# Loading 64 rows of the down weights once, and copying them on chip

## The chip, the cores and the metric

The kernel runs on one core of a Trainium2 chip. The time is the device time of one execution in microseconds. Five engines run their own instruction streams and meet at semaphores: TensorE (PE), VectorE (DVE), ScalarE (ACT), GpSimd (POOL) and SyncE (SP), which issues most of the DMA transfers.

## The reference, cut to what matters

Two transformer layers on 2048 tokens of 512 values. The part that the change touches is the expert layer of the first: a router picks 4 of 16 experts for each token, and one shared expert takes all tokens.

```python
topk_w = topk_w / (topk_w.sum(axis=-1, keepdims=True) + 1e-20)
combine = jnp.zeros((T, E), x.dtype).at[jnp.arange(T)[:, None], topk_idx].add(topk_w)
def step(acc, xs):
    gu_w, d_w, c = xs                      # gu_w (384, 512), d_w (512, 192)
    gu = x @ gu_w.T
    g, u = jnp.split(gu, 2, axis=1)
    y = jax.nn.silu(g) * u @ d_w.T
    return (acc + c[:, None] * y, None)
routed, _ = jax.lax.scan(step, jnp.zeros_like(x), (gate_up_proj, down_proj, combine.T))
shared = jax.nn.silu(x @ shared_gate_w.T) * (x @ shared_up_w.T) @ shared_down_w.T
```

## The kernel before

All products are made in three parts to keep fp32 accuracy: each operand `a` is split into `a_hi` (a rounded copy, made by ScalarE) and `a_lo = a - a_hi` (made by VectorE or GpSimd), and TensorE adds `hi*hi + hi*lo + lo*hi`.

The expert stage works on tiles of 256 token rows that share one expert: 8 tiles of the shared expert, whose weights stay where they are, and then 47 routed ones. A tile is two halves of 128 rows; step `k` of the code is one half, `q = k % 2`. Tiles alternate between two slots `p` of weights. For each routed tile SyncE (`load_weights`, L503 to L518) loads `gu_raw` and `dn_raw` for the expert that a table names, GpSimd gathers the tile's rows into `xr` by indirect DMA (L713), and SyncE stores the two halves of the result, `yo`, to `Ys` (L523).

The down weights of an expert are 192 rows of 512 values. Rows 0 to 127 fill `dn_raw[:, p, 0]`. The remaining 64 rows stand twice in `dn_raw[:, p, 1]`, in partitions 0 to 63 and in 64 to 127 (`FR` is 64, `FH` 96): TensorE multiplies the last 64 hidden values of both halves of a tile there side by side, each with its own group of 64 partitions. In L1700 the rows `FR*r` to `FR*(r+1)` serve half `r`:

```python
for n, (h_, d_) in enumerate(((h_hi, dn_hi), (h_hi, dn_lo), (h_lo, dn_hi))):
    for r in range(2):
        rows = slice(FR * r, FR * (r + 1))
        ins = pe.matmul(pD[:, r], h_[rows, 2], d_[rows, wp, 1], start=False, stop=n == 2)
```

The order on each engine is written out by hand and fixed. For a step of odd `k`, by engine:

- ScalarE: `x_hi` of the next half (L897), `h_hi` of the half before (L909), then the down weights of the next tile, `dn_hi` (L891), then `sg`, the silu of this half's gate (L903). For even `k` there is `gu_hi` (L885) in the place of `dn_hi`, and the two copies `yo` (L919) at the end.
- VectorE: `x_lo` (L1295), `h_lo` (L1310), the gated product `hh` (L1302 for `q` 0, L1304 and L1305 for `q` 1), and for odd `k` the down weights' `dn_lo` (L1318).
- TensorE: it turns the next half's rows (`x_turn`, L1669) and the half before's `hh` (`h_turn`, L1683, L1685), then gate and up of this half (`product3`, L1528 to L1530), then the down product of the half before (`down`, L1693 to L1700).
- GpSimd: the gathers, and `gu_lo` (L693). It makes `dn_lo` only for the first two slots, ahead of the stage.

The wait of `dn_hi` and `gu_hi` for their weights counts the DMAs of a tile, 16 a DMA (`weights_loaded`).

Of the kernel before, what the change touches and what calls it, by code (L numbers as in the profile page):

```python
# [16 lines left out]
F32 = mybir.dt.float32  # L17
# [5 lines left out]
ALU = mybir.AluOpType  # L23
ACT = mybir.ActivationFunctionType
AX = mybir.AxisListType

P = 128
# [14 lines left out]
FH = FI // 2  # L42
FR = FI - P
# [52 lines left out]
def done(n, credit=2):  # L96


    return n + 1 + credit
# [18 lines left out]
def build(nc, x, ctx, ctxT, Wi, bi, Wf, bf, ln_scale, router_wT, e_bias, gate_upT, downT,  # L118
          w_gateT, w_upT, w_downT, out):
    with ExitStack() as stack:  # L120
        def sem(name):
            return stack.enter_context(nc.semaphore(name))
# [118 lines left out]
        dn_raw = a3("dn_raw", [P, 2, 2, E])  # L241
        gu_hi = a3("gu_hi", [P, 2, KC, 2 * FI], F32R)
        gu_lo = a3("gu_lo", [P, 2, KC, 2 * FI], F32R)
        dn_hi = a3("dn_hi", [P, 2, 2, E], F32R)
        dn_lo = a3("dn_lo", [P, 2, 2, E], F32R)
# [73 lines left out]
        ew_loaded = [sem(f"ew_loaded{p}") for p in range(2)]  # L319
        row_gathered = [[sem(f"row_gathered{p}{q}") for q in range(2)] for p in range(2)]  # L320
        gw_hi, gw_lo, dw_hi, dw_lo = sem("gw_hi"), sem("gw_lo"), sem("dw_hi"), sem("dw_lo")
# [44 lines left out]
        def place(t):  # L366

            return t // CPB, t % CPB, t % 2
# [49 lines left out]
        def weights_loaded(i, m):  # L418

            skipped = 0 if isinstance(i, int) and 2 * i + m < 2 else SHARED_T // 2 - 1  # L420
            return 80 * (i + m // 2 + 1 - skipped)

# [30 lines left out]
        def _(sp):  # L455
# [24 lines left out]
            for t in range(NT):  # L480
                b, c, p = place(t)
                if c % 2 == 0:
                    m = t // 2 % 2
# [20 lines left out]
            def load_weights(i, m, e=None):  # L504
                p, n = m % 2, 2 * i + m
                if not isinstance(i, int):
                    n = sp.snap(n)
                for s in (gw_hi, gw_lo, dw_hi, dw_lo):
                    sp.wait_ge(s, done(n - 2))
                sp.sem_inc(sp_note, 1)  # L510
                if e is None:
                    e = sp.value_load(etab[0:1, bass.ds(n, 1)], min_val=0, max_val=NE)
                sp.dma_start(gu_raw[:, p], gate_upT[bass.ds(e, 1)].rearrange("o p k f -> p (o k) f")).then_inc(ew_loaded[p], 16)
                down = downT[bass.ds(e, 1)].rearrange("o p j f -> p (o j) f")
                sp.dma_start(dn_raw[0:FH, p, 0], down[:, 0]).then_inc(ew_loaded[p], 16)
                sp.dma_start(dn_raw[FH:P, p, 0], down[0:P - FH, 1]).then_inc(ew_loaded[p], 16)
                sp.dma_start(dn_raw[0:FR, p, 1], down[P - FH:, 1]).then_inc(ew_loaded[p], 16)
                sp.dma_start(dn_raw[FR:P, p, 1], down[P - FH:, 1]).then_inc(ew_loaded[p], 16)  # L518

            def store_half(i, k):  # L520
                u, q = 4 * i + k, k % 2
                sp.wait_ge(y_e, done(u))
                sp.dma_start(Ys[bass.ds((u - 2 * SHARED_T) * P, P), :], yo[:, q]).then_inc(ys_written[q], 16)  # L523

            load_weights(0, 0, e=0)
            load_weights(0, 1, e=0)

            sp.wait_ge(xn2_ready, NT)
            sp.dma_start(Xt.rearrange("(t p) f -> p t f", p=P), xn2[:, :, :]).then_inc(shared_stored, 16)
            sp.wait_ge(shared_stored, 16)  # L530
            sp.wait_ge(etab_ready, 1)
            load_weights(S_LOOPS - 1, 4)
            for m in (3, 4):
                load_weights(S_LOOPS, m)
# [54 lines left out]
        def _(pool):  # L589
            for s in (gw_lo, dw_lo, fw_lo, fh_lo_ready, y_added):  # L590
                pool.sem_inc(s, 2)
            steps = Steps(pool, pool_step)
# [102 lines left out]
            def dn_split(n):  # L695
                p = n % 2
                pool.wait_ge(dw_hi, done(n))
                pool.tensor_tensor(dn_lo[:, p], dn_raw[:, p], dn_hi[:, p].bitcast(F32), ALU.subtract).then_inc(dw_lo, 1)

            for m in range(2):  # L700
                gu_split(m)
                dn_split(m)
# [75 lines left out]
        def _(act):  # L778
# [4 lines left out]
            steps = Steps(act, act_step)  # L783
# [97 lines left out]
            def gu_split(i, m):  # L881
                p, n = m % 2, 2 * i + m
                act.wait_ge(ew_loaded[p], weights_loaded(i, m))
                act.wait_ge(gu_e, done(2 * n - 3, 3))
                act.activation(gu_hi[:, p], gu_raw[:, p], ACT.Copy).then_inc(gw_hi, 1)  # L885

            def dn_split(i, m):
                p, n = m % 2, 2 * i + m
                act.wait_ge(ew_loaded[p], weights_loaded(i, m))
                act.wait_ge(dn_e, done(2 * n - 3, 3))  # L890
                act.activation(dn_hi[:, p], dn_raw[:, p], ACT.Copy).then_inc(dw_hi, 1)  # L891

            def x_split(i, k):
                u, q = 4 * i + k, k % 2
# [32 lines left out]
            def step(i, k, looped, routed, stored):  # L927
                if looped or 4 * i + k + 1 < HALVES:
                    x_split(i, k + 1)
                h_split(i, k - 1)  # L930
                if not stored:
                    for t in hots(4 * i + k - 1):
                        tokens_of(t)
                if routed and k % 2 == 1 and (looped or 2 * i + (k + 1) // 2 < ETILES) and not kept(i, (k + 1) // 2):
                    dn_split(i, (k + 1) // 2)
                if routed and k % 2 == 0 and (looped or 2 * i + (k + 2) // 2 < ETILES):
                    gu_split(i, (k + 2) // 2)
                silu(i, k)
                if k % 2 == 0:
                    y_keep(i, k - 2, stored)  # L940
                    y_keep(i, k - 1, stored)
# [3 lines left out]
            for m in range(2):  # L945
                gu_split(0, m)
                dn_split(0, m)
# [91 lines left out]
        def _(dve):  # L1039
# [3 lines left out]
            steps = Steps(dve, dve_step)  # L1043
# [14 lines left out]
            def stats_of(t):  # L1058
                steps(dve.bn_stats(stats[:, t, :], X[:, t, :]))
                return dve.bn_aggr(mv[:, t, :], stats[:, t, :])  # L1060

            def normed(dst, t):
                return dve.tensor_scalar(dst, X[:, t, :], mv[:, t, 0:1], rstd[:, t:t + 1], ALU.subtract, ALU.mult)
# [4 lines left out]
            for b in range(B):  # L1068
                dve.wait_ge(x_loaded[b], 16)
                for i in range(CPB):  # L1070
                    ins = stats_of(CPB * b + i)
# [6 lines left out]
                for i in range(CPB):  # L1078
                    ins = normed(qn[:, b % 2, i, :], CPB * b + i)
# [17 lines left out]
            for c in range(CPB):  # L1097
                ins = dve.tensor_scalar(DG[:, c, :], ident[:, :], dec[:, c:c + 1], None, ALU.mult)
# [216 lines left out]
            def dn_split(i, m):  # L1315
                p, n = m % 2, 2 * i + m
                dve.wait_ge(dw_hi, done(n))
                dve.tensor_tensor(dn_lo[:, p], dn_raw[:, p], dn_hi[:, p].bitcast(F32), ALU.subtract).then_inc(dw_lo, 1)  # L1318

            def ahead(u):  # L1320
                if u == 1:
# [28 lines left out]
            def step(i, k, looped, routed, unrolled=False):  # L1350
                if looped or 4 * i + k + 1 < HALVES:
                    x_split(i, k + 1)
                h_split(i, k - 1)
                if unrolled:
                    ahead(4 * i + k)
                gate(i, k)
                if routed and k % 2 == 1 and (looped or 2 * i + (k + 1) // 2 < ETILES) and not kept(i, (k + 1) // 2):
                    dn_split(i, (k + 1) // 2)
# [107 lines left out]
            for t in range(NT):  # L1466
                ins = dve.bn_aggr(mv[:, t, :], stats[:, t, :])
# [369 lines left out]
```

## Time and profile before

| | us |
|---|---|
| median of 3 runs | 1483.0 |
| lowest, highest | 1480.04, 1487.82 |
| the profiled execution | 1483.12 |
| its span in the trace | 1481.4 |

The trace times every instruction of one execution from the span's start. The profile's rows name the line, the engine, the tiles written and read, and how long an engine stood idle ahead of an instruction and for whom. "busy" of neighbours overlaps where the engine takes up the next one before the last has drained, so the starts say more than the durations. The mean granted clock of TensorE over the span was 0.919 of full speed.

### The profile page before, as it was taken

Reading aid. Unit: us, or ns where it says so; the run is one execution under the profiler, and the core shown is the slowest. Engines: PE = TensorE matmul, PEld = TensorE weight load, DVE = VectorE, ACT = ScalarE, POOL = GpSimd, SP = SyncE. Lnnn points to the kernel's source line nnn. Section 1 sums busy time; section 2 is a strip of 40 time slices with the busy share of each in tenths; the row PEclk is TensorE's granted clock in tenths of the full one; section 3 lists DMA queues with packets and bytes.
Section 4 is the critical chain, followed back from the end, with each engine's and each line's share of the span. In section 5 each row is a group of like instructions: output and inputs, shape, how many; then the busy total and the mean of one; then the engine's idle time right before and its main releaser. Section 6 shows DMA issues by size and latency. Waiting matters only on the chain.

```text
span 1481.4 us, 22169 instructions
## 1 busy us (share of the span) xinstructions
PE 1253.0 (85%) x7384; PEld 1035.7 (70%) x7384; DVE 709.5 (48%) x1228; ACT 577.0 (39%) x1010; POOL 661.7 (45%) x416
## 2 busy tenths in 40 slices
PE   5546627887999999999953778799999999999998
PEld 2236617766788878888742556688888888888886
DVE  5369996395444444444437997442222222222222
ACT  1446622434576666677642433231211122121111
POOL 0089923324666766576637772122323132231311
PEclk9878975699999999999985888899999999999999
DMA  7088620321799998898957561201101010100002
GB/s 240 21 253 245 182 72 1 114 72 50 227 290 299 292 284 274 285 289 270 274 190 225 158 198 42 85 1 43 39 5 43 0 42 0 42 0 0 0 29 86
DMA packets 90437, 194.96 MB, mean 132 GB/s; under 512 B 13200, under 2 KB 29584, under 8 KB 90384
## 3 DMA queue, kind: packets, MB, share of 16 engines
q1 hardware_dynamic: 77744, 152.83, 32.0%
q0 software_dynamic: 12640, 41.43, 9.6%
q8 instruction: 32, 0.52, 0.1%
q14 instruction: 21, 0.17, 0.0%
HBM read 160.67 MB, written 33.55 MB: 131 GB/s over the span
## 4 chain that ended last, share of the span: by engine, by line
PE 60%; DVE 7%; DMA 4%; POOL 4%; issue 3%; ACT 1%; SPq 1%; DVEq 0%; ACTq 0%; POOLq 0%
PE pB L1528 9%; PE pB L1529 8%; PE pB L1530 8%; PE pA L1528 4%; PE pA L1529 4%; PE pA L1530 4%; PE pA L1669 3%; DMA xr<-Xt,rowtok 3%; POOL G L741 2%; PE pD L1700 2%; DVE X L1382 2%; PE pD L1530 2%; PE pC L1530 2%; PE pC L1529 2%; PE pD L1529 2%
## 5 line engine op out<-in xcount | busy, mean ns | idle before, releaser
L767 POOL TENSOR_TENSOR fh_lo<-fh,fh_hi 128x512 fp32r<-128x512 f32 x64 | 81.6, 1297 | 400.0 <-ACT fh_hi L1021 400.0
L693 POOL TENSOR_TENSOR gu_lo<-gu_raw,gu_hi 128x1536 fp32r<-128x1536 f32 x49 | 171.1, 3493 | 136.4 <-ACT gu_hi L885 136.4
L1487 DVE TENSOR_TENSOR fh<-fsg,pB 128x512 f32<-128x512 f32 x64 | 44.0, 688 | 321.6 <-ACT fsg L1017 321.6
L1017 ACT ACTIVATE fsg<-pA 128x512 f32<-128x512 f32 x64 | 38.4, 600 | 404.7 <-PE pB L1530 404.7
L1528 PE MATMUL pB<-gu_hi,x_hi 128*128 128x384 f32 x440 | 161.5, 367 | 4.2 <-DVE x_lo L1295 4.2
L1529 PE MATMUL pB<-gu_lo,x_hi 128*128 128x384 f32 x440 | 151.4, 344 | 0.0
L1530 PE MATMUL pB<-gu_hi,x_lo 128*128 128x384 f32 x440 | 151.3, 344 | 0.0
L1295 DVE TENSOR_TENSOR x_lo<-pA,x_hi 128x512 fp32r<-128x512 f32 x110 | 75.8, 690 | 131.2 <-ACT x_hi L897 131.1
L713 POOL DMA_INDIRECT xr<-Xt,rowtok x94 | 97.4, 1037 | 21.2 <-issue 16.9
L1528 PE MATMUL pA<-f_hi,w_hi 128*128 128x512 f32 x256 | 100.4, 392 | 0.0
L1529 PE MATMUL pA<-f_lo,w_hi 128*128 128x512 f32 x256 | 100.1, 391 | 0.0
L1530 PE MATMUL pA<-f_hi,w_lo 128*128 128x512 f32 x256 | 100.0, 391 | 0.0
L1529 PE MATMUL pB<-f_lo,w_hi 128*128 128x512 f32 x256 | 99.6, 389 | 0.0
L1528 PE MATMUL pB<-f_hi,w_hi 128*128 128x512 f32 x256 | 99.6, 389 | 0.0
L1530 PE MATMUL pB<-f_hi,w_lo 128*128 128x512 f32 x256 | 99.6, 389 | 0.0
L897 ACT ACTIVATE x_hi<-pA 128x512 fp32r<-128x512 f32 x110 | 66.1, 602 | 71.5 <-PE pA L1669 70.3
L1528 PEld LDWEIGHTS pB<-gu_hi,x_hi 128*128 128x128 f32 x440 | 86.0, 196 | 5.8 <-DVE x_lo L1295 4.6
L741 POOL DMA_INDIRECT G<-Ys,slot x64 | 71.8, 1121 | 37.3 <-issue 18.4
L1529 PEld LDWEIGHTS pB<-gu_lo,x_hi 128*128 128x128 f32 x440 | 86.0, 195 | 0.0
L1530 PEld LDWEIGHTS pB<-gu_hi,x_lo 128*128 128x128 f32 x440 | 85.4, 194 | 0.0
L885 ACT ACTIVATE gu_hi<-gu_raw 128x1536 fp32r<-128x1536 f32 x49 | 72.9, 1488 | 28.6 <-DMA dn_raw<-downT 25.4
L919 ACT ACTIVATE yo<-pD 128x512 f32<-128x512 f32 x110 | 59.8, 595 | 56.7 <-PE pD L1700 56.4
(279 smaller groups left out, 3094.5 us busy)
## 6 DMA issues: line engine op xcount, KB each, us to landing
gu_raw<-gate_upT SPq DMA_DIRECT2D x49, 768.0 KB
Ys<-yo SPq DMA_DIRECT2D x94, 256.0 KB, 4.7
Mb<-M_dram SPq DMA_DIRECT2D x8, 2048.0 KB, 11.9
dn_raw<-downT SPq DMA_DIRECT2D x98, 128.0 KB
dn_raw<-downT SPq DMA_DIRECT2D x49, 192.0 KB
X<-x SPq DMA_DIRECT2D x4, 1024.0 KB, 12.1
ctxTb<-ctxT SPq DMA_DIRECT2D x4, 1024.0 KB, 13.3
cx<-ctx SPq DMA_DIRECT2D x16, 256.0 KB, 6.2
```

Of the source, the lines that this page charges most:

```text
L693: pool.tensor_tensor(gu_lo[:, p], gu_raw[:, p], gu_hi[:, p].bitcast(F32), ALU.subtract).then_inc(gw_lo, 1)
L713: pool.indirect_dma_start(out=xr[:, p, q, :], out_offset=None, in_=Xt, in_offset=bass.IndirectOffsetOnAxis(ap=rowtok[:, r:r + 1], axis=0)) ...
L741: pool.indirect_dma_start(out=G[:, i, k, :], out_offset=None, in_=Ys, in_offset=bass.IndirectOffsetOnAxis(ap=slot[:, t, k:k + 1], axis=0)) ...
L767: pool.tensor_tensor(fh_lo[:, k % 2, j], fh[:, j], fh_hi[:, k % 2, j].bitcast(F32), ALU.subtract).then_inc(fh_lo_ready, 1)
L885: act.activation(gu_hi[:, p], gu_raw[:, p], ACT.Copy).then_inc(gw_hi, 1)
L897: act.activation(flat(x_hi[:, q]), pA[:, q], ACT.Copy).then_inc(x_hi_e, 1)
L919: act.activation(yo[:, q], pD[:, q], ACT.Copy).then_inc(y_e, 1)
L1295: dve.tensor_tensor(flat(x_lo[:, q]), pA[:, q], flat(x_hi[:, q]).bitcast(F32), ALU.subtract).then_inc(x_lo_e, 1)
L1528: pe.matmul(out_, ah, bh, start=c == 0, stop=False)
L1529: pe.matmul(out_, ah, bl, start=False, stop=False)
L1530: ins = pe.matmul(out_, al, bh, start=False, stop=c == n - 1)
L1669: ins = pe.transpose(pA[:, q, c * P:(c + 1) * P], rows[:, c * P:(c + 1) * P], ident[:, :])
```

## The change

The fourth DMA of the down weights, which loads the same 64 rows a second time, is taken out. In its place ScalarE and VectorE (GpSimd for the first two tiles) write their halves of these rows to both groups of partitions, and read them from partitions 0 to 63 of `dn_raw` for both. What was one instruction on 128 partitions and 1024 columns becomes one on 128 x 512 and two on 64 x 512. The count of the wait goes from 80 to 64. On GpSimd each of the three waits for the one before, and the two splits are waited for.

```diff
--- before.py
+++ after.py
@@ -418,7 +418,7 @@
         def weights_loaded(i, m):
 
             skipped = 0 if isinstance(i, int) and 2 * i + m < 2 else SHARED_T // 2 - 1
-            return 80 * (i + m // 2 + 1 - skipped)
+            return 64 * (i + m // 2 + 1 - skipped)
 
 
 
@@ -515,7 +515,6 @@
                 sp.dma_start(dn_raw[0:FH, p, 0], down[:, 0]).then_inc(ew_loaded[p], 16)
                 sp.dma_start(dn_raw[FH:P, p, 0], down[0:P - FH, 1]).then_inc(ew_loaded[p], 16)
                 sp.dma_start(dn_raw[0:FR, p, 1], down[P - FH:, 1]).then_inc(ew_loaded[p], 16)
-                sp.dma_start(dn_raw[FR:P, p, 1], down[P - FH:, 1]).then_inc(ew_loaded[p], 16)
 
             def store_half(i, k):
                 u, q = 4 * i + k, k % 2
@@ -695,7 +694,13 @@
             def dn_split(n):
                 p = n % 2
                 pool.wait_ge(dw_hi, done(n))
-                pool.tensor_tensor(dn_lo[:, p], dn_raw[:, p], dn_hi[:, p].bitcast(F32), ALU.subtract).then_inc(dw_lo, 1)
+                steps(pool.tensor_tensor(dn_lo[:, p, 0], dn_raw[:, p, 0], dn_hi[:, p, 0].bitcast(F32), ALU.subtract))
+                for r in range(2):
+                    ins = pool.tensor_tensor(dn_lo[FR * r:FR * (r + 1), p, 1], dn_raw[0:FR, p, 1], dn_hi[0:FR, p, 1].bitcast(F32), ALU.subtract)
+                    if r == 0:
+                        steps(ins)
+                ins.then_inc(dw_lo, 1)
+                pool.wait_ge(dw_lo, done(n))
 
             for m in range(2):
                 gu_split(m)
@@ -888,7 +893,9 @@
                 p, n = m % 2, 2 * i + m
                 act.wait_ge(ew_loaded[p], weights_loaded(i, m))
                 act.wait_ge(dn_e, done(2 * n - 3, 3))
-                act.activation(dn_hi[:, p], dn_raw[:, p], ACT.Copy).then_inc(dw_hi, 1)
+                act.activation(dn_hi[:, p, 0], dn_raw[:, p, 0], ACT.Copy)
+                act.activation(dn_hi[0:FR, p, 1], dn_raw[0:FR, p, 1], ACT.Copy)
+                act.activation(dn_hi[FR:P, p, 1], dn_raw[0:FR, p, 1], ACT.Copy).then_inc(dw_hi, 1)
 
             def x_split(i, k):
                 u, q = 4 * i + k, k % 2
@@ -1315,7 +1322,10 @@
             def dn_split(i, m):
                 p, n = m % 2, 2 * i + m
                 dve.wait_ge(dw_hi, done(n))
-                dve.tensor_tensor(dn_lo[:, p], dn_raw[:, p], dn_hi[:, p].bitcast(F32), ALU.subtract).then_inc(dw_lo, 1)
+                dve.tensor_tensor(dn_lo[:, p, 0], dn_raw[:, p, 0], dn_hi[:, p, 0].bitcast(F32), ALU.subtract)
+                for r in range(2):
+                    ins = dve.tensor_tensor(dn_lo[FR * r:FR * (r + 1), p, 1], dn_raw[0:FR, p, 1], dn_hi[0:FR, p, 1].bitcast(F32), ALU.subtract)
+                ins.then_inc(dw_lo, 1)
 
             def ahead(u):
                 if u == 1:
```

What stands on ScalarE in the loop over routed tiles, around the down weights of slot 0, before:

```order
L919 ACTIVATE yo<-pD 128x512 [waits ys_written1,y_added,dn_e]
L895 REGISTER_ALU
L897 ACTIVATE x_hi<-pA 128x512 [waits gu_e,xT_e]
L909 ACTIVATE h_hi<-pC 128x128 [waits dn_e,hT_e]
L891 ACTIVATE dn_hi<-dn_raw 128x1024 [waits dn_e,ew_loaded0]
L903 ACTIVATE sg<-pB 128x192 [waits hh_e,gu_e]
```

and in the changed kernel:

```order
L926 ACTIVATE yo<-pD 128x512 [waits ys_written1,y_added,dn_e]
L902 REGISTER_ALU
L904 ACTIVATE x_hi<-pA 128x512 [waits gu_e,xT_e]
L916 ACTIVATE h_hi<-pC 128x128 [waits dn_e,hT_e]
L896 ACTIVATE dn_hi<-dn_raw 128x512 [waits dn_e,ew_loaded0]
L897 ACTIVATE dn_hi<-dn_raw 64x512
L898 ACTIVATE dn_hi<-dn_raw 64x512
L910 ACTIVATE sg<-pB 128x192 [waits hh_e,gu_e]
```

The one copy ahead of `sg` has become three, and only the first waits for a semaphore; nothing else has moved.

VectorE in the same loop, same place in the tile, before:

```order
L1295 TENSOR_TENSOR x_lo<-pA,x_hi 128x512 [waits x_hi_e]
L1310 TENSOR_TENSOR h_lo<-pC,h_hi 128x128 [waits h_hi_e]
L1304 TENSOR_TENSOR hh<-sg,pB 128x64 [waits hT_e,sg_e]
L1305 TENSOR_TENSOR hh<-sg,pB 128x128
L1318 TENSOR_TENSOR dn_lo<-dn_raw,dn_hi 128x1024 [waits dw_hi]
L1295 TENSOR_TENSOR x_lo<-pA,x_hi 128x512 [waits x_hi_e]
L1310 TENSOR_TENSOR h_lo<-pC,h_hi 128x256 [waits h_hi_e]
L1302 TENSOR_TENSOR hh<-sg,pB 128x192 [waits hT_e,sg_e]
```

and in the changed kernel:

```order
L1302 TENSOR_TENSOR x_lo<-pA,x_hi 128x512 [waits x_hi_e]
L1317 TENSOR_TENSOR h_lo<-pC,h_hi 128x128 [waits h_hi_e]
L1311 TENSOR_TENSOR hh<-sg,pB 128x64 [waits hT_e,sg_e]
L1312 TENSOR_TENSOR hh<-sg,pB 128x128
L1325 TENSOR_TENSOR dn_lo<-dn_raw,dn_hi 128x512 [waits dw_hi]
L1327 TENSOR_TENSOR dn_lo<-dn_raw,dn_hi 64x512 x2
L1302 TENSOR_TENSOR x_lo<-pA,x_hi 128x512 [waits x_hi_e]
L1317 TENSOR_TENSOR h_lo<-pC,h_hi 128x256 [waits h_hi_e]
L1309 TENSOR_TENSOR hh<-sg,pB 128x192 [waits hT_e,sg_e]
```

The subtraction `dn_lo` is now three instructions that stand between the second part of `hh` and the next `x_lo` and `h_lo`.

## Rows read from the trace of the kernel before

**Rows 1.** Busy time of each engine by stretch; (x) are instructions; granted clock, DMA share, GB/s

```profile
300.00:310.00 10.00, 8.79 (x66) 7.14 (x65) 9.59 (x21) 3.20 (x9) 2.75 (x3) 1.00 0.00 0
444.00:752.00 308.00, 297.16 (x1724) 252.26 (x1723) 138.52 (x294) 206.03 (x369) 205.66 (x109) 0.99 0.92 285
...
555.00:560.00 5.00, 5.00 (x21) 4.75 (x21) 1.51 (x5) 2.09 (x5) 4.41 (x3) 0.66 0.85 223
```

**Rows 2.** Timeline of ScalarE, starts of `dn_hi`; columns: start us, duration us, engine, line

```profile
385.18 1.09 ACT L891 ACTIVATE dn_hi<-dn_raw 128x1024 fp32r<-128x1024 f32 x1
...
393.16 1.08 ACT L891 ACTIVATE dn_hi<-dn_raw 128x1024 fp32r<-128x1024 f32 x1
...
441.26 1.08 ACT L891 ACTIVATE dn_hi<-dn_raw 128x1024 fp32r<-128x1024 f32 x1
...
751.04 1.06 ACT L891 ACTIVATE dn_hi<-dn_raw 128x1024 fp32r<-128x1024 f32 x1
```

**Rows 3.** Waits, 386 to 752 us: us in total, times, longest

```profile
ACT gu_hi L885 <- DMA dn_raw<-downT: 25.4, 20, 3.1
...
PE pA L1669 <- DMA xr<-Xt,rowtok: 10.8, 8, 3.3
```

**Rows 4.** Timeline of ScalarE in one tile

```profile
612.44 1.09 ACT L919 ACTIVATE yo<-pD 128x512 f32<-128x512 f32 x2 [0.45 <-PE pD L1700]
613.41 0.60 ACT L897 ACTIVATE x_hi<-pA 128x512 fp32r<-128x512 f32 x1
613.89 0.30 ACT L909 ACTIVATE h_hi<-pC 128x128 fp32r<-128x128 f32 x1
614.04 1.08 ACT L891 ACTIVATE dn_hi<-dn_raw 128x1024 fp32r<-128x1024 f32 x1
615.17 0.33 ACT L903 ACTIVATE sg<-pB 128x192 f32<-128x192 f32 x1
```

**Rows 5.** Timeline of VectorE in the same tile

```profile
614.66 0.28 DVE L1310 TENSOR_TENSOR h_lo<-pC,h_hi 128x128 fp32r<-128x128 f32 x1
...
615.67 0.28 DVE L1305 TENSOR_TENSOR hh<-sg,pB 128x128 f32<-128x128 f32 x1
615.87 1.22 DVE L1318 TENSOR_TENSOR dn_lo<-dn_raw,dn_hi 128x1024 fp32r<-128x1024 f32 x1
617.08 0.69 DVE L1295 TENSOR_TENSOR x_lo<-pA,x_hi 128x512 fp32r<-128x512 f32 x1
617.68 0.41 DVE L1310 TENSOR_TENSOR h_lo<-pC,h_hi 128x256 fp32r<-128x256 f32 x1
```

**Rows 6.** Timeline of TensorE in the same tile

```profile
614.99 0.50 PE L1693 MATMUL pD<-dn_hi,h_hi 128*128 128x512 f32 x1
615.33 0.40 PE L1694 MATMUL pD<-dn_lo,h_hi 128*128 128x512 f32 x1
...
616.24 0.27 PE L1683 MATMUL pC<-ident,hh 128*128 128x128 f32 x1
...
618.55 0.39 PE L1693 MATMUL pD<-dn_hi,h_hi 128*128 128x512 f32 x1
618.78 0.40 PE L1694 MATMUL pD<-dn_lo,h_hi 128*128 128x512 f32 x1
```

**Rows 7.** Groups by line and shape over the span: busy us, mean ns of one

```profile
L846 ACT ACTIVATE St<-Sc 32x128 f32<-32x128 f32 x48 | 14.5, 303 | 0.4
L987 ACT ACTIVATE s_hi<-sf 128x512 fp32r<-128x512 f32 x16 | 10.1, 632 | 0.5
...
L1414 DVE TENSOR_TENSOR q_lo<-qf,q_hi 128x512 fp32r<-128x512 f32 x16 | 10.9, 684 | 0.6 <-ACT q_hi L977 0.2
```

**Rows 8.** Timeline of VectorE: two neighbours that write different partitions

```profile
26.47 0.74 DVE L1047 TENSOR_SCALAR IG<-pC,gb 16x512 f32<-16x512 f32 x1 [0.42 <-PE pC L1550]
27.22 0.74 DVE L1048 TENSOR_SCALAR FG<-pC,gb 16x512 f32<-16x512 f32 x1
```

**Rows 9.** Timeline of TensorE: the first gate-and-up product of the stage

```profile
276.70 0.69 PE L1528 MATMUL pB<-gu_hi,x_hi 128*128 128x384 f32 x1 [4.16 <-DVE x_lo L1295]
```

## Prediction, made before the changed kernel ran

> **What bounds the kernel now.** I read the page first, for the busy time of each engine: TensorE is far ahead of the other four over the whole span. The down weights that the change touches are used only in the expert stage, so the rest of the span (the attention ahead of it, the second attention and the wide FFN behind it) is read no further: nothing there reads or writes the changed tiles.
>
> Inside the stage the view by stretches [rows 1] has TensorE busy for 297.2 of 308.0 us between 444 and 752 us, and the DMA engines at 0.92. Two things are thus near their limit, and the timeline must say which one sets the time of a tile. The copy of the down weights is done once per tile on ScalarE, so its starts are a clock of the stage [rows 2]. From 393.16 to 441.26 us there are 6 tiles: 8.02 us each, and TensorE has no gap in them. From the first to the last start, 385.18 to 751.04 us, there are 44 tiles in 365.9 us. 44 x 8.02 are 352.7 us, so 13.2 us were lost. The table of waits [rows 3] says to what: ScalarE waited 25.4 us for the weight loads, and TensorE 10.8 us for gathered rows, eight times, up to 3.3 us. TensorE's own instruction stream sets 8.02 us a tile; the transfers cost 13.2 us on top.
>
> Now one tile on the three engines. ScalarE [rows 4] does, in an unbroken row: two copies of the result (612.44), the input copy (613.41), the small `h_hi` (613.89), the down weights (614.04 to 615.12), and `sg` at 615.17. VectorE [rows 5] follows with the second part of `hh` (615.67, end 615.95), the down weights' low part (615.87 to 617.09), `x_lo` at 617.08 and `h_lo` from 617.68 to 618.09. TensorE [rows 6] turns `hh` at 616.24 and begins the next down product at 618.55. So `hh` is there 0.29 us ahead of its use and `h_lo` 0.46 us ahead. The same group shows what a use costs that has to wait: at 614.99 the down product began 0.05 us after its `h_lo` (614.66 + 0.28), and its successor started 0.34 us later instead of the 0.23 us that lie between the next two. So a wait ends 0.05 us behind the producer, and costs 0.11 us more for the exposed weight load. I take 0.24 us as the true margin of `hh` and 0.41 us as that of `h_lo`.
>
> **The change, part by part.**
>
> *One DMA less.* A tile moves 768 + 192 + 64 + 128 + 128 KB of weights, 512 KB of gathered rows and 512 KB of results, 2304 KB; 128 KB or 5.6% go. One issue on SyncE's queue goes too; nothing waits for that queue's issuing. The most that this can give is the 13.2 us above. It is not additive: see the sum.
>
> *ScalarE: one copy of 128x1024 becomes three of 512 columns.* In before it takes 1.08 us. A copy of 128x512 from SBUF takes 0.632 us [rows 7]. Having 64 partitions instead of 128 does not make it cheaper: the 32-partition copies of 128 columns, `St`, take 0.303 us [rows 7], as does the 128-partition `h_hi` [rows 4]. What counts is when the next one may start. Copies to the same partitions overlap: the two of `yo` and then `x_hi` start at 612.44 and 613.41 [rows 4], 0.97 us for two, though one such copy lasts 0.60. They start 0.49 us apart, 0.11 less than one lasts. Copies that move on to other partitions don't: 48 of `St`, each four to its own group of 32 partitions, fill 14.5 us, 0.302 us for one of 0.303 [rows 7]. The third new copy writes partitions 64 to 127, and `sg` behind it goes back to 0. So from the first start 0.53, then 0.64, then 0.65 us, and `sg` starts 1.82 us behind it. In before it starts 1.13 us behind. It is 0.69 us later, and `hh` with it. The transpose has a quarter of the down product's columns; I take 0.06 us for its exposed load, an estimate from those 0.11. TensorE is late by 0.69 - 0.24 + 0.06: **0.51 us**.
>
> *VectorE: one subtraction becomes three.* The old one lasts 1.22 us, and `x_lo` starts 1.21 us behind its start. A 128x512 subtraction of this kind takes 0.684 us [rows 7], and again does not shrink with the partitions: 16 of them by 512 take 0.74 us [rows 8]. The overlap of neighbours is 0.09 us (`x_lo` at 617.08, `h_lo` at 617.68, with 0.69 us for the first). The rows at 26.47 and 27.22 show the other case: the second writes 32 partitions further and starts 0.75 us behind one of 0.74 us. So the three hold the engine for 0.60 + 0.70 + 0.70 = 2.00 us. Counted from the end of `hh`: the down part starts at -0.08, `x_lo` at 1.92, `h_lo` at 2.52, which ends at 2.93, and TensorE could start at 2.98. Without a wait it would be there at 0.05 + 2.31 + 0.06 = 2.42. The stall is 0.56, with the exposed load **0.67 us**.
>
> These two stalls add: the first shifts both TensorE and VectorE, the second is counted from the shifted `hh`. Both stand in the half of a tile that has no slack; in the other half (input copy, `gu_hi`, `sg`) nothing becomes longer, so it gives nothing back. A tile goes from 8.02 to about 9.20 us, 1.18 more.
>
> The Trainium skill ("VectorE: DVE Perf Modes", section "Two Vector instructions with no wait between them") says that a Vector instruction whose first input or output begins in another 32-partition quadrant than the last one used is held until all earlier ones are finished. The trace agrees where it has such a pair, 0.75 us from start to start behind 0.74 us [rows 8]. By that rule the third subtraction and `x_lo` behind it are held, and the sum is the one above; without it the case is the second rival.
>
> *GpSimd* has the split only for the first two tiles, whose low parts are not needed before TensorE has done two gate-and-up products. I cost it at nothing; if that cover were gone it would cost, once, what VectorE's three instructions cost more, 0.8 us, or a small multiple of that on this engine.
>
> *The start.* Ahead of the first product, ScalarE copies both slots' down weights in one row with `x_hi`, and TensorE stood 4.2 us there for `x_lo` [rows 9]. Each of the two copies goes from 0.98 us (1.08 less the overlap) to 1.82: **1.7 us** together, on the path.
>
> **The sum.** 45 tiles x 1.18 = 53.1 us. The two tiles ahead of them, where TensorE waits anyway, between 0 and 1.2 us each: 1.2 us for both. The start: 1.7 us. Of the 13.2 us lost to transfers, about 11 come back. The DMA engines' work per tile was 0.92 x 8.3 = 7.7 us; less 5.6% it is 7.2 us in a tile of 9.2, a share of 0.78. The 2 us that I leave are for the tail, where 2 MB for the next stage go out ahead of the last gathers. Net 53.1 + 1.2 + 1.7 - 11 = +45.0 us. The profiled execution took 1483.1 us (span 1481.4), the median of the runs is 1483.0. Predicted: **1528 us**.
>
> Bounds: if nothing overlaps between any of the new instructions, 0.10 us more on ScalarE and 0.09 on VectorE, 1.37 us a tile, +9 us. If no transfer stall comes back, +11 us. If all neighbours overlap, see the second rival.
>
> **The rivals.**
>
> 1. *Faster: the loads were what hurt.* If the margins of `hh` and `h_lo` swallowed the longer copies, 5.6% less traffic would take away up to 13.2 us: 1483 - 11 = 1472. For it speaks that ScalarE idles 25 us for the loads [rows 3]. Against it, the margins are 0.24 and 0.41 us, and the additions 0.69 and 0.79 (2.00 - 1.21). It decides in its favour if the additions cost under 0.24 us a tile (11 / 45). 0.06. With an addition near that point it ends within 0.5%: 0.04.
> 2. *The copies overlap whatever partitions they write.* Then `sg` comes 3 x 0.53 = 1.59 us behind the first start, 0.46 later than now; the first stall is 0.28. On VectorE 3 x 0.60 = 1.80 take the place of 2.00, and the second is 0.47. 45 x 0.75 = 33.8, with 1 + 1.2 for the rest and 11 back: +25, **1508**. Against it stand `St` in [rows 7] and the pair in [rows 8]; but they are of other shapes and sources. 0.25.
> 3. *Only one of the two stalls lands*, because `x_hi` and `h_hi` move earlier against TensorE and the three engines settle in another rhythm: 45 x 0.5 to 0.67 less 11, about **1500**. The order on VectorE is fixed, which speaks against it. 0.08.
> 4. *TensorE's clock.* Behind a stall of some 3 us that ended at 554 us the granted clock was 0.66 over 5 us [rows 1], a mean of the levels 1.2 and 2.4 GHz. TensorE did 21 instructions there against 28 that it does in 5 us between 444 and 752 us (1724 / 308 x 5): 7 fewer, or 1.25 us. If the new gaps did that in each tile it would be 45 x 1.25 = +56 us on top, about 1584. But in 300 to 310 us TensorE was busy for 88% at a granted clock of 1.00, and 8.02 / 9.20 is 87%. 0.06.
>
> The likeliest, about 1528, has 0.51.
>
> **How the numbers follow.** The likeliest case spans 1515 to 1540: 1.0 us a tile with all stalls returned, to 1.37 with most. The range runs down through the second and third rival to 1499, and up to 1541; the faster, the unchanged and the clock case are left out, with 0.16, and the third rival's lower edge. No change means within 0.5% (7.4 us), about what a measurement of this kernel can tell. Faster 0.06, same 0.04, slower 0.90.
>
> **What would show it.** Right: three ScalarE instructions for `dn_hi` of about 0.63 us each, with `sg` starting 1.8 us behind the first; three for `dn_lo` of about 0.69, `x_lo` 2.0 us behind the first. TensorE waits for `hh` ahead of the transposes and for `h_lo` ahead of the down product in every tile; starts of `dn_hi` 9.2 us apart; DMA share near 0.78; ScalarE's wait of 25 us for the loads gone; granted clock still 1.00. Wrong: starts 8.0 us apart (first rival), `sg` at 1.6 us (second), only one of the two waits in the table (third), a granted clock under 0.95 over the stage (fourth). The step that I hold least sure is whether ScalarE waits at the change of partitions.

## The result, and the profile after

| | us |
|---|---|
| before, median of 4 runs | 1481.5 (1478.6 to 1487.8) |
| changed, median of 4 runs | 1528.9 (1521.7 to 1532.3) |
| ratio, 95% interval | 1.0307 (1.0256 to 1.0359) |
| the profiled execution of the changed kernel, its span | 1530.2, 1528.5 |

The kernel is 3.1% slower, and its median lies 0.9 us from the time that was predicted. That is closer than the forecast deserves: the single runs of the changed kernel lie between 1521.7 and 1532.3 us, and errors of about 2 us in single terms cancel, as the account below shows. The comparison of the traces is between two executions of 1481.4 and 1528.5 us of span, 47.1 us apart.

The view by stretches, the same stretch as in [rows 1]:

```profile
444.00:752.00 308.00, 287.28 (x1573) 225.64 (x1574) 151.09 (x332) 213.29 (x401) 181.25 (x101) 1.00 0.74 242
```

TensorE does 1573 instructions in these 308 us where it did 1724, at a granted clock of 1.00, and the DMA engines have gone from 0.92 to 0.74. So neither of the two that were near their limit is there now. TensorE's busy time falls less than its instructions do, from 297.2 to 287.3 us; an instruction behind a wait lasts longer in the rows (0.50 us where the first down product took 0.39). The starts of `dn_hi` (now L896) answer to [rows 2]:

```profile
392.07 0.66 ACT L896 ACTIVATE dn_hi<-dn_raw 128x512 fp32r<-128x512 f32 x1
...
797.82 0.65 ACT L896 ACTIVATE dn_hi<-dn_raw 128x512 fp32r<-128x512 f32 x1
```

There are 44 tiles from 392.07 to 797.82 us, 9.22 us each; the single ones lie between 9.11 and 9.29, so no tile was held up by a transfer any more. The waits over the routed tiles answer to [rows 3]; the two rows on DMA are gone, and TensorE (its weight loads first) waits in each tile for VectorE:

```profile
PEld pD L1703 <- DVE h_lo L1317: 32.4, 67, 0.7
PEld pC L1693 <- DVE hh L1312: 24.2, 44, 0.6
...
PE pD L1703 <- DVE h_lo L1317: 14.0, 44, 0.4
PE pC L1693 <- DVE hh L1312: 13.8, 44, 0.3
```

One tile on ScalarE, VectorE and TensorE, against [rows 4 to 6]:

```profile
604.31 0.65 ACT L896 ACTIVATE dn_hi<-dn_raw 128x512 fp32r<-128x512 f32 x1
604.83 0.63 ACT L897 ACTIVATE dn_hi<-dn_raw 64x512 fp32r<-64x512 f32 x1
605.47 0.63 ACT L898 ACTIVATE dn_hi<-dn_raw 64x512 fp32r<-64x512 f32 x1
606.13 0.33 ACT L910 ACTIVATE sg<-pB 128x192 f32<-128x192 f32 x1
```

```profile
606.72 0.28 DVE L1312 TENSOR_TENSOR hh<-sg,pB 128x128 f32<-128x128 f32 x1
606.92 0.68 DVE L1325 TENSOR_TENSOR dn_lo<-dn_raw,dn_hi 128x512 fp32r<-128x512 f32 x1
607.52 1.38 DVE L1327 TENSOR_TENSOR dn_lo<-dn_raw,dn_hi 64x512 fp32r<-64x512 f32 x2
608.93 0.69 DVE L1302 TENSOR_TENSOR x_lo<-pA,x_hi 128x512 fp32r<-128x512 f32 x1
609.53 0.41 DVE L1317 TENSOR_TENSOR h_lo<-pC,h_hi 128x256 fp32r<-128x256 f32 x1
```

```profile
607.05 0.33 PE L1693 MATMUL pC<-ident,hh 128*128 128x128 f32 x1 [0.32 <-DVE hh L1312]
607.22 0.27 PE L1695 MATMUL pC<-ident,hh 128*128 128x128 f32 x1
...
610.00 0.50 PE L1703 MATMUL pD<-dn_hi,h_hi 128*128 128x512 f32 x1 [0.31 <-DVE h_lo L1317]
610.33 0.39 PE L1704 MATMUL pD<-dn_lo,h_hi 128*128 128x512 f32 x1
```

On ScalarE the second copy starts 0.52 us behind the first, under its duration of 0.65; the third and `sg` start 0.64 and 0.66 us behind their predecessors of 0.63, with no overlap. `sg` comes 1.82 us behind the first copy. On VectorE the three subtractions and their gaps take 2.01 us from 606.92 to 608.93. `hh` ends at 607.00 and TensorE turns it at 607.05, after a wait; `h_lo` ends at 609.94 and the down product begins at 610.00, after a wait.

### The profile page after: what moved, and what is told of

It is laid out like the page before. It is cut to its first block, busy times and chain, and to the rows that moved or that the text cites. A ratio compares the mean times of both kernels' runs of the same rounds, so it can differ in the third digit from the quotient of the medians.

```text
span 1528.5 us, 22270 instructions
## 1 busy us (share of the span) xinstructions
PE 1283.8 (84%) x7384; PEld 1038.0 (68%) x7384; DVE 739.4 (48%) x1322; ACT 617.3 (40%) x1108; POOL 653.8 (43%) x420
## 4 chain that ended last, share of the span: by engine, by line
PE 46%; DVE 16%; issue 8%; ACT 7%; POOL 2%; DMA 1%; ACTq 1%; DVEq 0%; POOLq 0%; SPq 0%
PE pB L1538 5%; PE pB L1539 5%; PE pB L1540 5%; PE pA L1538 4%; PE pA L1539 4%; PE pA L1540 4%; DVE dn_lo L1327 3%; PE pD L1710 3%; DVE x_lo L1302 3%; DVE X L1392 2%; DVE dn_lo L1325 2%; PE pD L1539 2%; PE pC L1539 2%; PE pD L1540 2%; PE pD L1538 2%
## 5 line engine op out<-in xcount | busy, mean ns | idle before, releaser
L718 POOL DMA_INDIRECT xr<-Xt,rowtok x94 | 89.9, 957 | 21.3 <-issue 16.7
L1392 DVE SCALAR_TENSOR_TENSOR X<-G,ck,X 128x512 f32 (+1 forms) x64 | 67.2, 1077 | 12.1 <-DMA G<-Ys,slot 9.1
```

What stands on the lines that cost most here:

```text
L718: pool.indirect_dma_start(out=xr[:, p, q, :], out_offset=None, in_=Xt, in_offset=bass.IndirectOffsetOnAxis(ap=rowtok[:, r:r + 1], axis=0)) ...
L1392: ins = dve.scalar_tensor_tensor(out=token_rows(t), in0=G[:, i, k, :], scalar=ck[:, bass.ds(t, 1), k], in1=token_rows(t), op0=ALU.mult, op ...
```

## The experiments

Eight kernels. The runs of the kernel before on the same chips had medians of 1480.3 us (the first four) and 1481.0 us (the others).

**The instructions of the change with the old DMAs.**

```diff
@@ SyncE, changed kernel -> this one
+                sp.dma_start(dn_raw[FR:P, p, 1], down[P - FH:, 1]).then_inc(ew_loaded[p], 16)
```

The count of the wait is 80 a tile again, and GpSimd's split of the first two tiles is the one of the kernel before.

> The six instructions of the change, but all four DMAs of the down weights kept (the second copy of the rows is loaded and not read); GpSimd's split of the first two tiles as before. My theory: the time is made by the instructions alone. dn_hi starts 9.2 us apart, sg 1.8 us behind the first dn_hi, x_lo 2.0 us behind the first dn_lo. The transfers keep 7.7 us of work in a tile of 9.2 (share 0.83 to 0.84), so they lose no time although no byte is saved: within 4 us of the changed kernel, about 1528. Rival, the saved DMA matters: if the 5.6% less traffic gave back part of the stalls, this kernel is slower than the changed one by 5 to 13 us.

Measured: 1526.5 us (1525.6 to 1528.7), ratio 1.0303 (1.0264 to 1.0341), inside the interval of the changed kernel. Its row by stretches, and two starts of `dn_hi`, 9.27 us apart (the mean is 9.22):

```profile
444.00:752.00 308.00, 287.12 (x1570) 225.49 (x1569) 152.56 (x336) 214.41 (x404) 179.27 (x101) 1.00 0.79 257
```

```profile
601.08 0.65 ACT L891 ACTIVATE dn_hi<-dn_raw 128x512 fp32r<-128x512 f32 x1
...
610.35 0.66 ACT L891 ACTIVATE dn_hi<-dn_raw 128x512 fp32r<-128x512 f32 x1
```

The whole slowdown is in the instructions. The saved DMA takes the DMA engines from 0.79 to 0.74 (the expectation had 0.83 to 0.84 for the first of these) and gives no time that can be told: at 9.2 us a tile neither kernel's table of waits has a row on a DMA.

**The same number of instructions, none of which changes partitions.**

```diff
@@ ScalarE, kernel before -> this one (VectorE alike)
-                act.activation(dn_hi[:, p], dn_raw[:, p], ACT.Copy).then_inc(dw_hi, 1)
+                act.activation(dn_hi[:, p, 0], dn_raw[:, p, 0], ACT.Copy)
+                ins = act.activation(dn_hi[:, p, 1], dn_raw[:, p, 1], ACT.Copy)
+                if not isinstance(i, int) or 2 * i + m >= 2:
+                    ins = act.activation(spare_a[:, :], dn_raw[0:FR, p, 1], ACT.Copy)
+                ins.then_inc(dw_hi, 1)
```

> The kernel before with its four DMAs, and three instructions in the place of one on ScalarE and on VectorE, like those of the change in number and columns, but none moves to other partitions: 128x512, 128x512, and a 64x512 that starts at partition 0 and writes to a place that nobody reads. The result is complete. My theory, that neighbours which change their partitions don't overlap: without such a change sg comes 1.6 us behind the first dn_hi and x_lo 1.8 us behind the first dn_lo, a tile takes 8.02 + 0.75 = 8.8 us, and the kernel about 1508, 18 to 20 us below the one with the six instructions of the change. Rival, only the number of instructions counts: the same 9.2 us a tile and 1528 us.

Measured: 1504.0 us (1497.3 to 1507.0), ratio 1.0138 (1.0091 to 1.0186). The starts of `dn_hi` are 8.74 us apart. ScalarE and VectorE:

```profile
606.63 0.65 ACT L892 ACTIVATE dn_hi<-dn_raw 128x512 fp32r<-128x512 f32 x1
607.16 0.65 ACT L893 ACTIVATE dn_hi<-dn_raw 128x512 fp32r<-128x512 f32 x1
607.68 0.63 ACT L895 ACTIVATE spare_a<-dn_raw 64x512 fp32r<-64x512 f32 x1
608.20 0.32 ACT L908 ACTIVATE sg<-pB 128x192 f32<-128x192 f32 x1
```

```profile
600.20 1.28 DVE L1324 TENSOR_TENSOR dn_lo<-dn_raw,dn_hi 128x512 fp32r<-128x512 f32 x2
601.40 0.68 DVE L1325 TENSOR_TENSOR spare_v<-dn_raw,dn_hi 64x512 fp32r<-64x512 f32 x1
602.00 0.68 DVE L1300 TENSOR_TENSOR x_lo<-pA,x_hi 128x512 fp32r<-128x512 f32 x1
```

The neighbours are 0.52 us apart on ScalarE and 0.60 on VectorE (two in 1.20, the third behind them 0.60), and `sg` and `x_lo` come 1.57 and 1.80 us behind the first instruction, against 1.82 and 2.01 in the changed kernel. Durations are the same to 0.03 us. The same number of instructions thus costs 22.5 us less when they stay with their partitions. The change of partitions is 0.48 us of the 1.20 that a tile has gained.

One rival is left by this kernel: its third instruction also reads and writes the same partitions, while the one of the change reads 0 to 63 and writes 64 to 127. `St` in [rows 7] speaks against that as the cause on ScalarE. Each of its copies reads the same 32 partitions that it writes (L846, `St[rows, :, i]` from `Sc[rows]`), and only the step to the next group is a change; yet they don't overlap, while a copy of as many columns that changes nothing, `h_hi` at 613.89, lets `dn_hi` start 0.15 us behind it [rows 4].

**ScalarE's three instructions alone, and VectorE's alone** (four DMAs in both).

```diff
@@ ScalarE alone, kernel before -> this one
-                act.activation(dn_hi[:, p], dn_raw[:, p], ACT.Copy).then_inc(dw_hi, 1)
+                act.activation(dn_hi[:, p, 0], dn_raw[:, p, 0], ACT.Copy)
+                act.activation(dn_hi[0:FR, p, 1], dn_raw[0:FR, p, 1], ACT.Copy)
+                act.activation(dn_hi[FR:P, p, 1], dn_raw[0:FR, p, 1], ACT.Copy).then_inc(dw_hi, 1)
@@ VectorE alone, kernel before -> this one
-                dve.tensor_tensor(dn_lo[:, p], dn_raw[:, p], dn_hi[:, p].bitcast(F32), ALU.subtract).then_inc(dw_lo, 1)
+                dve.tensor_tensor(dn_lo[:, p, 0], dn_raw[:, p, 0], dn_hi[:, p, 0].bitcast(F32), ALU.subtract)
+                for r in range(2):
+                    ins = dve.tensor_tensor(dn_lo[FR * r:FR * (r + 1), p, 1], dn_raw[0:FR, p, 1], dn_hi[0:FR, p, 1].bitcast(F32), ALU.subtract)
+                ins.then_inc(dw_lo, 1)
```

> The kernel before with its four DMAs and the three instructions of the change on ScalarE alone. My theory: sg is 0.69 us later and TensorE waits 0.5 us for hh in each tile, and not for h_lo (ready 0.2 us ahead): 8.5 us a tile, 45 x 0.5 = +23, +1.7 at the start, and some 6 us of the transfer stalls come back: about +19, 1502 us. Rival, that one stall is swallowed by the rhythm of the engines: within 7 us of the kernel before.

> The kernel before with its four DMAs and the three instructions of the change on VectorE alone. My theory: hh is in time, h_lo is 0.79 us later against a margin of 0.41, and TensorE waits for it in each tile: 0.38 + 0.11 = 0.49 us, 8.5 us a tile, 45 x 0.49 = +22, less some 6 us of transfer stalls: about +16, 1499 us. With the one for ScalarE alone it adds up to the whole but for the transfer stalls, which can come back only once. Rival: VectorE has idle time elsewhere and takes it in, within 7 us of the kernel before.

Measured: ScalarE alone 1503.6 us (1499.6 to 1504.1), ratio 1.0136 (1.0096 to 1.0176), tiles of 8.58 and 8.67 us in turn. VectorE alone 1495.9 us (1493.7 to 1498.5), ratio 1.0097 (1.0059 to 1.0135), tiles of 8.49 and 8.57. Each alone costs TensorE one wait in a tile. The first rows are the waits with ScalarE alone, the second with VectorE alone:

```profile
PEld pC L1685 <- DVE hh L1307: 24.4, 45, 0.6
...
PE pC L1685 <- DVE hh L1307: 13.7, 43, 0.3
...
PEld pD L1695 <- DVE h_lo L1312: 3.6, 20, 0.2
```

```profile
PEld pD L1696 <- DVE h_lo L1310: 30.3, 67, 1.2
...
PE pD L1696 <- DVE h_lo L1310: 11.9, 46, 0.9
```

With ScalarE's alone, TensorE stands for `hh` and hardly for `h_lo` (3.6 us; 3.2 in the kernel before); with VectorE's, the other way round. Per tile they are +0.61 and +0.51 us, 1.12 together, and 1.20 when both are there. I take the rest to be the margin of `hh`, which VectorE's instructions alone still find unused; no run was made for it. ScalarE's rows also show where my first stall was too small:

```profile
608.21 0.33 PE L1685 MATMUL pC<-ident,hh 128*128 128x128 f32 x1 [0.32 <-DVE hh L1307]
608.38 0.27 PE L1687 MATMUL pC<-ident,hh 128*128 128x128 f32 x1
608.50 0.41 PE L1530 MATMUL pB<-gu_hi,x_hi 128*128 128x384 f32 x1
```

From the waiting transpose to the first gate product are 0.29 us. In the kernel before, without a wait, the transpose starts at 616.24 [rows 6] and the gate product here:

```profile
616.38 0.42 PE L1528 MATMUL pB<-gu_hi,x_hi 128*128 128x384 f32 x1
```

That is 0.14 us. So a wait at this place costs 0.15 us beyond the wait itself, not the 0.06 that I had derived from the down product. I call it the exposed weight loads, since the weight loads wait for `hh` there too (24.4 us in the rows above).

**One DMA less and nothing in its place.**

```diff
@@ SyncE, kernel before -> this one (and a count of 16 + 64 n in the wait)
-                sp.dma_start(dn_raw[FR:P, p, 1], down[P - FH:, 1]).then_inc(ew_loaded[p], 16)
+                if isinstance(e, int):
+                    sp.dma_start(dn_raw[FR:P, p, 1], down[P - FH:, 1]).then_inc(ew_loaded[p], 16)
```

> The kernel before, on all engines, but the routed tiles load the 64 rows once (the shared expert still twice), and nothing writes them to the other place: for the routed tiles partitions 64 to 127 of the second block keep the shared expert's rows, so that part of the down product of the second halves is not the reference's. It measures what the saved DMA is worth alone. dn_hi starts 8.02 us apart where nothing waits. My theory: the 13 us lost to transfers shrink but don't vanish, since the DMA engines still do 7.2 us of work in 8.0: 3 to 11 us faster than before, 1470 to 1477. Rival: the stalls are of another kind (a late gather, which less weight traffic doesn't help): within 2 us of before.

Measured: 1475.8 us (1472.0 to 1481.7), ratio 0.9954 (0.9938 to 0.9970): some 7 us faster by the ratio. Over the stretch of [rows 3], ScalarE's wait for the weights falls from 25.4 us to 7.3, and TensorE's for the rows from 10.8 to 4.4, of which 3.4 are one wait at the tail:

```profile
ACT gu_hi L886 <- DMA dn_raw<-downT: 7.3, 8, 2.1
...
PE pA L1670 <- DMA xr<-Xt,rowtok: 4.4, 3, 3.4
```

This is all that the change had to win at 8 us a tile, and what the six instructions had to stay under: 0.15 us a tile.

**The third instruction of each engine moved to where the engine is idle.**

```diff
@@ ScalarE, changed kernel -> this one: in step(), behind silu(i, k), for odd k
+                act.activation(dn_hi[FR:P, p, 1], dn_raw[0:FR, p, 1], ACT.Copy).then_inc(dw_up, 1)
@@ VectorE: in step(), behind h_split(i, k - 1), for even k
+                dve.wait_ge(dw_up, done(n))
+                dve.tensor_tensor(dn_lo[FR:P, p, 1], dn_raw[0:FR, p, 1], dn_hi[0:FR, p, 1].bitcast(F32), ALU.subtract).then_inc(dw_lo, 1)
```

> The changed kernel with three DMAs, but the third instruction of each engine is moved out of the half without slack: ScalarE writes partitions 64 to 127 behind sg, where it stood idle for 1.0 us, and VectorE in the next half behind h_lo, where it stood idle for 1.0 us. In the tight half two instructions of 512 columns without a change of partitions take the place of one of 1024: sg 1.13 us behind the first dn_hi as before (TensorE ends there), x_lo 1.2 us behind dn_lo. My theory: a tile is back at 8.0 us, the wait for h_lo and hh is gone, and the kernel is at 1470 to 1482 (+1.7 us at the start, less what the saved DMA gives; the next load starts some 1.7 us later, behind the moved subtraction). Rival: each extra instruction costs wherever it stands, because the engines' total work counts: 1500 or more.

Measured: 1483.2 us (1478.6 to 1486.2), ratio 1.0014 (0.9999 to 1.0030): no change against before, just above the 1470 to 1482 us that were expected, and some 45 us faster than the changed kernel, with the same instructions and DMAs in each routed tile. In the profiled execution:

```profile
414.66 0.66 ACT L896 ACTIVATE dn_hi<-dn_raw 128x512 fp32r<-128x512 f32 x1
415.18 0.63 ACT L897 ACTIVATE dn_hi<-dn_raw 64x512 fp32r<-64x512 f32 x1
415.89 0.33 ACT L916 ACTIVATE sg<-pB 128x192 f32<-128x192 f32 x1
416.24 0.63 ACT L904 ACTIVATE dn_hi<-dn_raw 64x512 fp32r<-64x512 f32 x1
417.11 0.60 ACT L910 ACTIVATE x_hi<-pA 128x512 fp32r<-128x512 f32 x1 [0.23 <-PE pA L1693]
```

```profile
ACT gu_hi L890 <- DMA dn_raw<-downT: 35.7, 38, 3.0
...
PE pA L1693 <- DMA xr<-Xt,rowtok: 6.3, 8, 3.1
```

`sg` starts 1.23 us behind the first copy, and the moved copy (416.24) is over before the next `x_hi` would start. Many tiles are back at 7.98 and 8.05 us. But ScalarE waits 35.7 us for the weights, more than before. My reading is that the moved subtraction ends later, that the next load starts behind it, and that this takes back what the saved DMA gives; the next two kernels try it.

**The large load no longer waits for the down weights' split,** on that kernel and on the kernel before.

```diff
@@ SyncE, load_weights
-                for s in (gw_hi, gw_lo, dw_hi, dw_lo):
+                for s in (gw_hi, gw_lo):
                     sp.wait_ge(s, done(n - 2))
...
                 sp.dma_start(gu_raw[:, p], ...)
+                for s in (dw_hi, dw_lo):
+                    sp.wait_ge(s, done(n - 2))
                 down = downT[bass.ds(e, 1)].rearrange("o p j f -> p (o j) f")
```

> The same with one more edit on SyncE: the load of the gate and up weights waits only for gw_hi and gw_lo, and the down weights' loads alone wait for dw_hi and dw_lo. The large load can start some 4 us earlier in a tile. My theory: what stalls are left come from loads that start too late, so they go: 8.02 us a tile throughout, 1468 to 1475. Rival: the DMA engines have no time left and the order of their work is all that changes: as the kernel without this edit.

> The kernel before, four DMAs and one instruction per engine, with that edit on SyncE alone. It tells whether the transfer stalls of before come from the time at which a load may start or from the amount. If from the time: 5 to 12 us faster than before. If from the amount (0.92 of the DMA engines' time is taken): within 3 us of before.

Measured: 1473.8 us (1472.1 to 1478.0), ratio 0.9955 (0.9932 to 0.9977) on the kernel with the moved instructions; 1473.7 us (1471.1 to 1478.0), ratio 0.9950 (0.9931 to 0.9968) on the kernel before. The waits for weights and rows in the two, and the rows by stretches:

```profile
PE pA L1695 <- DMA xr<-Xt,rowtok: 0.9, 3, 0.4
...
ACT gu_hi L892 <- DMA dn_raw<-downT: 0.2, 1, 0.2
```

```profile
PE pA L1671 <- DMA xr<-Xt,rowtok: 4.0, 5, 1.2
...
ACT gu_hi L887 <- DMA dn_raw<-downT: 1.8, 5, 0.5
```

```profile
444.00:744.00 300.00, 299.08 (x1753) 253.05 (x1752) 167.38 (x375) 234.05 (x450) 200.04 (x112) 1.00 0.86 278
```

```profile
444.00:744.00 300.00, 295.85 (x1734) 250.09 (x1733) 139.82 (x294) 206.60 (x369) 204.21 (x110) 1.00 0.94 291
```

Both beat both kernels of the case, by about 0.5% against before. With four DMAs the share is 0.94, higher than in the kernel before, and ScalarE's wait for weights is 1.8 us instead of 25.4. So an earlier start alone removes those waits, with all the bytes moved. Fewer bytes alone left 7.3 us of them, and gave the same time within the noise (1475.8 us). The two intervals overlap almost wholly: on top of the earlier load, the saved DMA in its best place gave nothing that these runs can tell.

## Why the prediction was right, point by point

- *What bounds a tile.* As said: TensorE's stream at 8.02 us, with 13 us of transfer stalls on top. One DMA less alone gave back about 7. Once a tile took 9.2 us, all 13 came back.
- *ScalarE, 0.69 us later.* Measured 1.82 us from the first copy to `sg`, as forecast. The step held least sure, that ScalarE waits at the change of partitions, is shown by the kernel with the same number of instructions: 1.57 us without the change.
- *The first stall, 0.51 us.* This step was sized too small: 0.60 us with ScalarE's instructions alone, because a wait at the transposes exposes 0.15 us, not 0.06.
- *VectorE, 2.00 us for the three.* Measured 2.01. One piece of its evidence was misread: the pair in [rows 8] does not write different partitions. L1047 writes `IG[32 * b:32 * b + NH]` and L1048 `FG[32 * b:32 * b + NH]`, the same ones; what moves on by 32 is what they read (`pC` and `gb`). So the pair shows a hold where the input moves, and the forecast needed one where only the output does. That came true: the third subtraction reads partitions 0 to 63 as the second does, writes 64 to 127, and the two take 1.38 us, twice 0.68 without overlap. **The second stall, 0.67 us**, was sized too large by nearly the same amount: from the waiting transpose to the down product are 2.95 us, of which 2.31 + 0.15 would pass anyway, so 0.49 and 0.11 behind it, 0.60. It is nearly one error in two places: the 0.09 us that the exposed loads were short at the transposes lengthen the first stall and shorten the second. So the sum hardly moved: 1.20 us a tile where 1.18 was forecast.
- *The sum against the two traces.* 44 tiles are 39.9 us longer (405.75 against 365.86): 53.0 from the tiles and 13.1 back from the stalls, of which I had kept 2 in the tail; nothing of them was left in this stretch. The start cost 1.6 us (from the first `dn_hi` to the first product 6.51 us, before 4.92; forecast 1.7):

```profile
280.42 0.69 PE L1538 MATMUL pB<-gu_hi,x_hi 128*128 128x384 f32 x1 [5.76 <-DVE x_lo L1302]
```

  The stretch from there to the first of the 44 tiles grew by 3.2 us, where I had 1.2; it is 108.5 us before and 111.7 in the changed kernel. It also took 110.3 us in the kernel with one DMA less and 108.4 in the one with the early load, and neither changes an instruction of ScalarE or VectorE; so up to 2 us of the 3.2 can be scatter, and the rest stays open. Another 2.1 us stand ahead of the stage, where nothing was changed: the first `dn_hi` starts at 271.78 us before and at 273.91 in the changed kernel, and in the other kernels of this case that leave everything ahead of the stage as it is, between 271.44 and 274.84. That is the scatter between executions. The rest of the program behind the tiles took 730.4 and 730.7 us. The parts add up to the 47.1 us between the traces: 53.0 - 13.1 + 1.6 + 3.2 + 2.1 + 0.3. The forecast had +45.0, so 2 us of what was measured, those ahead of the stage, have nothing to do with the change.
- *GpSimd* was costed at nothing. With its old split, in the kernel with four DMAs, the first product also stands 6.51 us behind the first `dn_hi` (272.03 to 278.54 us), so nothing of the start is GpSimd's.
- *The likeliest span.* Its lower end, 1515, does not follow from its own terms: 45 x 1.0 + 1.2 + 1.7 - 13.2 is +34.7, which gives 1518.
- *The DMA share* was forecast at 0.78 and is 0.74. I had scaled the busy time of before by the bytes; it also fell with all bytes moved (below).
- *The rivals.* The full overlap (second) is refuted by the changed kernel's own rows, and is what happens when partitions stay the same, with 1504 us where I had 1508. Only one stall landing (third) is seen only when only one engine's instructions are there. TensorE's clock (fourth) stayed at 1.00 with a gap twice in each tile. The first would have needed additions under 0.24 us a tile, 0.15 by the measured worth of the DMA.

## What to carry to other kernels

Ask of each extra instruction in which part of the cycle it stands, and measure the margin there before it is added: the same six instructions and three DMAs took 1529 us or 1483 us by their place. Saved bytes are worth only the time that engines wait for them (here 7 us of 1481), and a load that may start earlier can give the same for nothing (1473.7 us against 1475.8). Two half-sized pieces are not half the price: here an instruction on 64 partitions and 512 columns took 0.63 us on ScalarE and 0.68 on VectorE, where one on 128 took 0.65 and 0.68. One that goes to other partitions than its neighbour also lost the overlap with it, 0.64 us from start to start where it was 0.52 on ScalarE.

## What the runs showed of the hardware

- The DMA engines' busy time for the same bytes is not a constant. With 2304 KB a tile it was, as an estimate from share and tile, 0.92 x 8.32 = 7.65 us in the kernel before and 0.79 x 9.22 = 7.28 us with the six instructions and four DMAs. A lower load per time is not the whole reason. The kernel with one DMA less and the one with the moved instructions and the early load move the same bytes at the same rate, and their shares differ by 0.03:

```profile
444.00:744.00 300.00, 297.37 (x1743) 252.12 (x1739) 139.80 (x296) 207.90 (x372) 203.89 (x112) 1.00 0.89 277
```

  That is one DMA less; the other, with 0.86 and 278, stands above. So a share scaled by bytes alone was too high here, and what else sets it stays open.
- VectorE held the instructions that the prediction's rule named (the Trainium skill, "VectorE: DVE Perf Modes", section "Two Vector instructions with no wait between them"): the third subtraction and `x_lo` behind it waited for the end of what came before (two of 0.68 us fill 1.38, and `x_lo` starts 0.03 us later). In the kernel with the same partitions the starts are 0.60 us apart.
- ScalarE behaved in the same way at the same places, 0.64 and 0.66 us from start to start behind copies of 0.63, against 0.52 with the same partitions.
